# Memory layer: 32 rounds with momentum and weights stacked on partitions, silu on ScalarE, and the read taken behind the update

### Which function is being tuned?

```python
D = 32; CHUNK = 64; LR = 0.1; GRAD_SCALE = 0.1; MAX_GRAD_NORM = 1.0; EPS = 1e-06
def _mem_loss(p, k_t, v_t):
    pred = jax.nn.silu(k_t @ W1.T) @ W2.T
    return jnp.sum((pred - v_t) ** 2)
def step(carry, xs):                       # one token
    Sm, Wm = carry
    gt, et, tt, at = xs
    Sm = et[:, None] * Sm - tt[:, None] * gt
    Wm = (1.0 - at[:, None]) * Wm + Sm
    return ((Sm, Wm), Wm)
for c0 in range(0, S, CHUNK):
    g = _grad_fn(W_state, k[:, sl], v[:, sl]) * GRAD_SCALE
    gn = jnp.maximum(jnp.linalg.norm(g, axis=-1, keepdims=True), EPS)
    g = g * jnp.minimum(MAX_GRAD_NORM / gn, 1.0)
    (S_state, W_state), Wtraj = jax.lax.scan(step, (S_state, W_state), xs)
    h = jax.nn.silu(jnp.einsum('btd,btod->bto', q[:, sl], W1t))
    outs.append(jnp.einsum('bto,btpo->btp', h, W2t))
```

### What was edited?

The state becomes `tt_T`: momentum on partitions 0 to 31 and weights on 32 to 63, three blocks of 32 columns (first matrix, second matrix, second matrix turned). The 64 tokens' clipped factors `tt_Z` are written on partitions 64 to 127 of the same tile, so that one product over 128 partitions gives old state times decay plus the tokens' updates; `tt_L` holds the decays above and the keys or factors times rates below. A read is one product of the same kind with `tt_R`, and another with `tt_m2`. ScalarE computes `Silu` and `Tanh` instead of `Sigmoid`. The DMAs per round go; `tt_L` is filled once per 512 tokens. The whole read of round n-1 stands inside round n. The entry work is reordered, and the input copies of two of the four groups go to VectorE.

```diff
         def tt_pe(pe):
...
             def prepare(n):
                 c, k = n // NC8 + 1, n % NC8
+                if n == 2:
+                    mean(2, 4)
+                if n == 10:
+                    mean(3, 4)
                 if c < NCH:
-                    if k == 0:
-                        mean_e(c, 4)
-                    if k == 1:
-                        mean_a(c, 5)
-                    if k == 2:
-                        tokens(c, 6)
                     if k == 3:
-                        rates(c, 4)
+                        tokens(c, 5, 0, 4)
                     if k == 4:
-                        key_query(c, 7)
+                        tokens(c, 5, 4, 8)
+                    if k == 5:
+                        key_query(c, 6, 0, 4)
+                    if k == 6:
+                        key_query(c, 6, 4, 8)
                 elif k < 4:
                     experts_turn(k)
...
+            def grad(n, p, ret):
+                c, s, h = n // NC8, tt_T[p], tt_H[p]
...
+                    pe.wait_ge(S("tt_w1"), n)
...
+                nc.tensor.matmul(PS[lo, 0, 0:MC], s[lo, 0:32], one(tt_c, lo, n), start=True, stop=True).then_inc(S("tt_zf"), 1)
+                nc.tensor.matmul(PS[tok, 0, 0:32], one(tt_c, lo, n), s[lo, 0:32], start=True, stop=True).then_inc(S("tt_zt"), 1)
...
+                pe.wait_ge(S("tt_hf"), n + 1)
+                nc.tensor.matmul(PS[lo, 1, 0:MC], s[lo, 32:64], h[lo, 64:128], start=False, stop=True, skip_group_check=True).then_inc(S("tt_pf"), 1)
+                nc.tensor.matmul(PS[tok, 1, 0:32], h[lo, 64:128], s[lo, 32:64], start=True, stop=True).then_inc(S("tt_pt"), 1)
                 if ret:
+                    ret(0)
...
+                pe.wait_ge(S("tt_dpf"), n + 1)
+                nc.tensor.matmul(PS[tok, 2, 64:96], tt_dpf[lo], s[lo, 64:96], start=True, stop=True).then_inc(S("tt_dh"), 1)
                 if ret:
                     ret(1)
...
+                if n < NM - 1:
+                    less_values(n + 1)
+                prepare(n)
                 if ret:
                     ret(2)
...
+                L = tt_L[:, n]
+                pe.wait_ge(S("tt_cl"), n + 1)
+                nc.tensor.matmul(PS[key, 6, 0:32], L[:, 0:64], s[:, 0:32], start=True, stop=True).then_inc(S("tt_u1"), 1)
+                pe.wait_ge(S("tt_dps"), n + 1)
+                nc.tensor.matmul(PS[key, 2, 32:64], L[:, 128:192], s[:, 64:96], start=True, stop=True)
+                pe.wait_ge(S("tt_hs"), n + 1)
+                nc.tensor.matmul(PS[key, 2, 0:32], L[:, 64:128], s[:, 32:64], start=True, stop=True).then_inc(S("tt_u2"), 1)
+
+            def ret(n, p, j):
...
+                    nc.tensor.matmul(PS[lo, 3, 0:MC], s[:, 0:32], tt_R[:, n], start=True, stop=True).then_inc(S("tt_rz"), 1)
                 if j == 1:
                     pe.wait_ge(S("tt_rh"), n + 1)
+                    nc.tensor.matmul(PS[:, 3, 64:128], tt_H[p][lo], tt_hq[lo], start=True, stop=True).then_inc(S("tt_rkh"), 1)
                 if j == 2:
                     pe.wait_ge(S("tt_rm"), n + 1)
+                    nc.tensor.matmul(PS[lo, 3, 128:192], s[:, 32:64], tt_m2, start=True, stop=True).then_inc(S("tt_rout"), 1)
...
         def tt_act(act):
...
-            nc.scalar.preload_act_table_set("sigmoid_and_others")
+            nc.scalar.preload_act_table_set("silu_and_others")
...
+            def grad(n, p, ret):
+                act.wait_ge(S("tt_zf"), n + 1)
+                nc.scalar.activation(tt_H[p][lo, 64:128], PS[lo, 0, 0:MC], ACT.Silu).then_inc(S("tt_hf"), 1)
+                act.wait_ge(S("tt_zt"), n + 1)
+                nc.scalar.activation(tt_Z[p][tok, 64:96], PS[tok, 0, 0:32], ACT.Silu).then_inc(S("tt_ht"), 1)
+                nc.scalar.activation(tt_tanh[tok], PS[tok, 0, 0:32], ACT.Tanh, scale=0.5).then_inc(S("tt_tanh"), 1)
+                act.wait_ge(S("tt_pf"), n + 1)
+                nc.scalar.activation(tt_dpf[lo], PS[lo, 1, 0:MC], ACT.Copy).then_inc(S("tt_dpf"), 1)
+                act.wait_ge(S("tt_ht"), n + 1)
+                nc.scalar.activation(tt_j[0][tok], tt_Z[p][tok, 64:96], ACT.Square, scale=2.0, accum_out=tt_n[tok, 0:1]).then_inc(S("tt_sq"), 1)
                 if ret:
                     ret(0)
...
+                act.wait_ge(S("tt_u2"), n + 1)
+                nc.scalar.activation(tt_T[1 - p][key, 32:96], PS[key, 2, 0:64], ACT.Copy).then_inc(S("tt_w2"), 1)
...
         def tt_dve(dve):
...
+            def grad(n, p, ret):
...
+                prepare(n)
+                dve.wait_ge(S("tt_tanh"), n + 1)
...
+                nc.vector.scalar_tensor_tensor(out=tt_A[tok], in0=tt_tanh[tok], scalar=1.0, in1=z[tok, 64:96], op0=ALU.subtract, op1=ALU.mult).then_inc(S("tt_A"), 1)
+                dve.wait_ge(S("tt_A"), n + 1)
+                nc.vector.tensor_tensor(tt_B[tok], tt_tanh[tok], tt_A[tok], ALU.subtract).then_inc(S("tt_B"), 1)
+                dve.wait_ge(S("tt_pt"), n + 1)
+                nc.vector.tensor_tensor(z[tok, 32:64], PS[tok, 1, 0:32], tt_vt[tok, n], ALU.subtract).then_inc(S("tt_dpt"), 1)
...
+                nc.vector.tensor_tensor_reduce(tt_j[1][tok], z[tok, 32:64], z[tok, 32:64], tt_n[tok, 0:1], 1e-10, ALU.mult, ALU.add, tt_n[tok, 1:2]).then_inc(S("tt_n1"), 1)
...
+                nc.vector.scalar_tensor_tensor(out=z[tok, 0:32], in0=tt_B[tok], scalar=1.0, in1=PS[tok, 2, 64:96], op0=ALU.add, op1=ALU.mult).then_inc(S("tt_dz"), 1)
...
+                nc.vector.tensor_tensor_reduce(tt_j[2][tok], z[tok, 0:32], z[tok, 0:32], tt_k2[tok, n:n + 1], tt_n[tok, 1:2], ALU.mult, ALU.add, tt_n[tok, 2:3]).then_inc(S("tt_n2"), 1)
...
                 if ret:
                     ret(1)
                 dve.wait_ge(S("tt_clip"), n + 1)
+                nc.vector.scalar_tensor_tensor(out=tt_T[p][tok, 0:96], in0=tt_n[tok, 3:4].broadcast_to([MC, 96]), scalar=0.1, in1=z[tok], op0=ALU.min, op1=ALU.mult).then_inc(S("tt_cl"), 1)
...
+                prepare_late(n)
+                dve.wait_ge(S("tt_u1"), n + 1)
+                nc.vector.tensor_copy(tt_T[1 - p][key, 0:32], PS[key, 6, 0:32]).then_inc(S("tt_w1"), 1)
```

More of the change, by code:

```diff
@@ L2034, in program @@
         NM = T // MC
-        tt_w = arena.f32(2 * 96)
+        tt_w = arena.f32(P + 96)
         tt_cw = arena.f32(6)
-        tt_mask = arena.f32(2 * P + 1)
-        tt_st = [arena.f32(6 * MD) for _ in range(2)]
+        tt_mask = arena.f32(P + NCH)
+        tt_T = [arena.f32(3 * MD) for _ in range(2)]
         tt_woT = arena.f32(P)
         tt_gw = arena.f32(P)
[L2041 to L2045, removed]
-        tt_ret = arena.f32(T)
[L2047 to L2056, removed]
+        tt_L = arena.f32_3(NM, 6 * MD)
+        tt_vt = arena.f32_3(NM, MD)
+        tt_R = arena.f32_3(NM, MC)
+        tt_RR = arena.f32_3(NM, MC)
+        tt_X = arena.f32(T)
+        tt_Y = arena.f32(T)
+        tt_ret = arena.f32(T)
+        tt_H = [arena.f32(2 * MC) for _ in range(2)]
+        tt_Z = [arena.f32(3 * MD) for _ in range(2)]
+        tt_tanh, tt_A, tt_B = arena.f32(MD), arena.f32(MD), arena.f32(MD)
+        tt_j = [arena.f32(MD) for _ in range(3)]
+        tt_dpf = arena.f32(MC)
+        tt_n = arena.f32(4)
         tt_hq = arena.f32(MC)
-        tt_hab = arena.f32_3(2, MC)
         tt_m2 = arena.f32(MC)
-        tt_wn = arena.f32(3 * MD)
+        tt_neg = arena.f32(MD)
+        tt_nth = arena.f32_3(8, NCH)
+        tt_ec = arena.f32_3(NM, 2)
+        tt_k2 = arena.f32(NM)
+        tt_kk = arena.f32_3(8, MD)
         tt_mhalf = arena.f32(1)
-        tt_rs = [arena.f32(2 * MD) for _ in range(2)]
         tt_eps = arena.f32(1)
-        tt_G = arena.f32(T)
         tt_xp = arena.f32(T + 3)
         tt_c = arena.f32(T)
+        tt_th, tt_spl = arena.f32(CH), arena.f32(CH)
         tt_gate = z_xc
         tt_e, tt_a = z_sq, z_std
[L2070 to L2073, removed]
         tt_q0 = tt_gate
@@ L2108, in of, with one @@
             return slice(NC8 * c, NC8 * (c + 1))
-        tok = slice(0, MC)
+        def one(buf, rows, n):
+            return buf[rows, n * MC:(n + 1) * MC]
         def tt_sp(sp):
             sp.dma_start(tt_w, d["tt_w"]).then_inc(S("tt_kvq_in"), 16)
-            sp.dma_start(mo_ar1, d["mo_ar1"]).then_inc(S("mo_ar_in"), 16)
[L2114 to L2120, removed]
-                sp.dma_start(t, d["mo_" + n]).then_inc(S("mo_w_in"), 16)
[L2122 to L2136, removed]
@@ new lines, in tt_sp @@
+            sp.dma_start(tt_woT[lo], d["tt_woT"]).then_inc(S("mo_w_in"), 16)
+            for t, n in ((mo_bm1, "bm1"), (mo_w1, "w1"), (mo_b1, "b1"), (mo_ar2, "ar2"), (mo_w2, "w2"), (mo_bm2, "bm2")):
+                sp.dma_start(t, d["mo_" + n]).then_inc(S("mo_w_in"), 16)
+            for c in range(NCH):
+                sp.wait_ge(S("tt_decay"), c + 1)
+                for b in range(1, 3):
+                    sp.dma_start(tt_L[key, of(c), 2 * MD * b:2 * MD * (b + 1)], tt_L[key, of(c), 0:2 * MD]).then_inc(S("tt_decay_in"), 16)
@@ L2138, in tt_rounds, with projected @@
+            at_early_sp(sp)
```

(126 more changed lines are left out.)

439 lines of the change are left out of this document (181 added, 258 removed).

### What did one profiled run look like?

The page is one execution under the profiler, slowest core; times in us unless marked ns, Lnnn a source line. Parts: engine busy times, 40 slices in busy tenths (PEclk is TensorE's granted clock), DMA queues, the critical chain, the costliest instruction groups (busy, mean ns, idle before and its releaser), DMA issues.

```text
span 4153.0 us, 122676 instructions
## 1 busy us (share of the span) xinstructions
PE 3728.4 (90%) x50710; PEld 2050.7 (49%) x50710; DVE 3081.7 (74%) x5283; ACT 2546.8 (61%) x3806; POOL 1266.8 (31%) x1098
## 2 busy tenths in 40 slices
PE   6789999999999999977898999999998798999998
PEld 2355555555555555545644555555554233333333
DVE  7798988888989888945645676666666776777772
ACT  6466666666666666644335565655554476767775
POOL 0566656655656666612100000000002021111121
PEclk8899999999999999986569999999999799999999
DMA  2122222223222222211000000000001311111100
GB/s 72 36 69 78 70 61 80 72 62 85 68 80 68 66 78 75 65 33 34 23 27 3 4 4 4 4 3 4 4 7 37 95 21 21 20 21 20 25 2 11
DMA packets 85555, 167.52 MB, mean 40 GB/s; under 512 B 23353, under 2 KB 37385, under 8 KB 83745
## 3 DMA queue, kind: packets, MB, share of 16 engines
q1 hardware_dynamic: 84769, 158.84, 14.7%
q10 hardware_dynamic: 223, 0.61, 0.1%
HBM read 40.93 MB, written 8.52 MB: 12 GB/s over the span
## 4 chain that ended last, share of the span: by engine, by line
PE 33%; issue 7%; DVE 7%; ACT 5%; POOL 0%; DMA 0%; ACTq 0%; DVEq 0%; POOLq 0%; SPq 0%
PE banks L1768 6%; PE banks L3087 5%; PE banks L1731 3%; ACT arena L3232 2%; PE banks L1749 2%; DVE arena L1938 2%; PE banks L3045 2%; PE banks L3061 2%; PE banks L1787 2%; DVE arena L1957 1%; DVE arena L3315 1%; ACT arena L1868 1%; PE banks L3065 1%; PE banks L3068 1%; PE banks L3049 1%
## 5 line engine op out<-in xcount | busy, mean ns | idle before, releaser
L3315 DVE TENSOR_REDUCE arena<-banks 128x2 f32<-128x1024 f32 x512 | 614.1, 1223 | 202.3 <-PE banks L3052 96.2
L3232 ACT ACTIVATE arena<-banks 128x1024 f32<-128x1024 f32 x512 | 521.3, 1024 | 221.1 <-PE banks L3068 104.4
L1428 POOL TENSOR_TENSOR arena<-arena 128x512 f32<-128x512 f32 x384 | 424.5, 1127 | 631.7 <-DVE arena L1311 624.2
L1432 POOL TENSOR_TENSOR arena<-arena 128x1024 f32<-128x1024 f32 x192 | 532.9, 2775 | 15.1
L1938 DVE CUSTOM_DVE_ANT_0 arena<-arena,banks 128x512 f32<-128x512 f32 (+3 forms) x640 | 361.8, 603 | 146.1 <-issue 141.0
L960 PE MATMUL banks<-arena 128*128 128x512 f32 x768 | 372.1, 629 | 26.8 <-issue 14.2
L1876 ACT ACTIVATE arena<-banks 128x512 f32<-128x512 f32 (+3 forms) x320 | 168.9, 528 | 340.0 <-PE banks L1750 338.9
L3087 PE MATMUL banks<-arena 128*32 128x256 f32 x4096 | 334.6, 393 | 18.6 <-issue 13.4
L1868 ACT ACTIVATE arena<-arena 128x128 f32<-128x128 f32 (+15 forms) x256 | 328.7, 1285 | 13.9 <-DVE arena L1950 9.6
L1731 PE MATMUL banks<-arena 64*128 64x512 f32 (+3 forms) x1280 | 320.8, 577 | 6.9 <-issue 4.7
L2020 POOL COPY arena<-arena 128x512 f32<-128x512 f32 x32 | 19.7, 615 | 1002.7 <-DVE arena L1964 1002.7
(11 more groups left out here) (464 smaller groups left out, 7731.6 us busy)
## 6 DMA issues: line engine op xcount, KB each, us to landing
arena<-arena SPq DMA_DIRECT2D x768, 64.0 KB
arena<-arena SPq DMA_DIRECT2D x96, 384.0 KB, 3.6
arena<-arena SPq DMA_DIRECT2D x96, 128.0 KB, 3.4
arena<-in_lf_wqkv SPq DMA_DIRECT2D x6, 1024.0 KB, 5.4
arena<-arena SPq DMA_DIRECT2D x8, 512.0 KB
arena<-features_k SPq DMA_DIRECT2D x30, 128.0 KB
arena<-features_q SPq DMA_DIRECT2D x15, 216.0 KB
arena<-in_lf_wqkv SPq DMA_DIRECT2D x6, 512.0 KB, 3.8
```

The lines of the kernel that those rows point to most:

```text
L1428: nc.gpsimd.tensor_tensor(r[:, :, e * H2:(e + 1) * H2], q[:, j, :, (1 - e) * H2:(2 - e) * H2], s[:, j, 1, e * H2:(e + 1) * H2].unsqueeze(1 ...
L1432: nc.gpsimd.tensor_tensor(a, a, lf_rb, ALU.add).then_inc(S("lf_rot" + x), 1)
L3232: nc.scalar.activation(bi_PT[n % 4], PS[:, 2 * bi_slot("S", n):2 * bi_slot("S", n) + 2].rearrange("p a b -> p (a b)"), ACT.Exp).then_inc(S ...
L3315: nc.vector.tensor_reduce(bi_max[j % 2][:, t, :, c], PS[:, 2 * slot:2 * slot + 2], AX.X, ALU.max).then_inc(S("bi_mx"), 1)
```

### How long did it take before?

| | |
|---|---|
| median of 3 runs | 4153.07 us (4151.57 to 4156.34) |
| profiled execution, its own time | 4154.81 us |
| its span | 4153.0 us |
| PE / PEld busy | 3728.4 us (90%) / 2050.7 us (49%) |
| DVE / ACT / POOL busy | 3081.7 us (74%) / 2546.8 us (61%) / 1266.8 us (31%) |
| rounds, first to last product of a round's start | 1912.65 to 2127.97 us |
| granted clock in 1968.00 to 2134.50 us | 0.50 |
| PE / DVE / ACT / POOL busy in those 166.50 us | 142.74 / 98.36 / 53.32 / 17.33 us |

### What did the forecast say?

The prediction took the rounds to be bound by latency, not by any engine. With 68 us less in the rounds and 5 us less in the entry, 4153 - 73 = 4080 us, range 4060 to 4104.

### Did it help?

Change in run time: -1.7%.

The kernel after took 4079.54 us (median of 4 runs, 4074.97 to 4086.55), the kernel before 4152.32 us. The ratio is 0.9828, 95% interval 0.9808 to 0.9847: 1.7% faster, about 71 us. A second series of both gave 0.9834 (0.9818 to 0.9851). The whole program scatters by some microseconds from run to run, so what follows is read from stretches of the profiles. All rows are of one layer, from its normalisation's first product to the next layer's.

What follows compares the result with a forecast made beforehand.

Steps and rivals of the forecast that it cites:

- the mechanism for rounds without preparation: In rounds without preparation: a string of small operations on four engines, each released by the one before; 6.45 us before.
- The length of a plain round: A round without preparation after the change: its chain of products, ScalarE, VectorE, GpSimd steps and hand-overs takes about 4.2 us.
- The missing term: In each round: the read was said to run beside the chain, outside the 4.2 us counted.
- What preparation costs: In the rounds: 20 us allowed for the experts' turn in four rounds and convolutions, scans and masks delaying VectorE.
- no engine binds the rounds: In the 32 rounds: they are bound by latency, not by any engine.
- The rounds in sum: All rounds: 32 x 4.2 + 20, about 154 us instead of 222, 68 us less.
- its 5 us: In the entry: loses the first features' DMA and much packing, keeps projections, softplus and expert logits; 5 us less.
- The way to the other side: In every round: silu and tanh share no table, two 1.28 us loads add 82 us, total 4162 us; chance of slower 0.04.

### Why was the prediction right?

The forecast was 4080 us and 4079.54 was measured. The direction was right, and so was the mechanism for rounds without preparation; the sum was right because terms that were off cancelled.

**The main cause.** The 32 rounds of the memory layer are a chain of small steps that wait for one another, and the change shortened it. With both kernels profiled twice, the rounds took 221.7 and 221.8 us before, 164.4 both times after, 57 of about 71 us. In a round without preparation (6.45 to 4.58 us) 1.08 us came off between the update's first product and the next round's first product, where a single product over stacked momentum and weights and one copy took the place of four products and three VectorE operations before the next round could start; 0.58 us came off ahead of the power and 0.21 behind it. Copying the new state only after all three update products gave 0.35 us per plain round and 11 us in the rounds back, with the same work. The silu part alone, put into the kernel before, was worth 0.24 us per round and 7.4 us in all. The DMAs per round were worth little: without them a plain round of the kernel before took 6.38 us instead of 6.45, and the kernel 4149.64 us against 4149.44. Momentum and weights stacked were not tried alone, so their own share is read from the rows. Nor is it told apart how much of the 1.08 us is the shorter chain and how much the fewer products: after the change TensorE's queue, from the update product to back-propagation, is free for only 0.05 us, and the chain through copy and silu is within about 0.1 us of it.

**The length of a plain round was forecast too small.** It was put at 4.2 us from four products, two ScalarE steps, five VectorE steps, the power and 0.5 us of hand-overs; it is 4.58. From start to start in the timeline after, four products take 1.80 us, two ScalarE steps 0.60, four VectorE steps 1.25 (there are four in series and not five, but the norm alone holds 0.40) and the power 0.58: 4.23 us, as forecast. The missing term is the read, which the forecast let run beside the chain: its first product stands 0.35 us ahead of back-propagation in TensorE's queue. Taking the read out gave only 0.16 us back, because VectorE then waited for ScalarE's square: the work beside the chain was not free, but within 0.2 us of it. Over 32 rounds this term was 12 us short.

**What preparation costs was about right, by a mechanism named only in part.** 20 us were allowed beyond plain rounds, for the experts' turn on TensorE in four rounds and for convolutions, scans and masks that delay VectorE. Measured between the first and the last power, 31 rounds took 159.75 us, 17.8 more than 31 times 4.58. The experts' turn made 4.8 of it (four rounds of 5.79 us). Nearly all the rest is TensorE's too: 9.0 in twelve prepared rounds of 5.33, in which it turns or multiplies four chunks for the next tokens, and 3.4 in two rounds of 6.26, into which the change puts one product of 2.07 us. VectorE's preparation is left with about 0.6. The limit in those rounds is TensorE's full queue at clock 0.50: with the power computed twice, a plain round grew by 0.62 us and a prepared one not at all, and with the read left out, VectorE's preparation unchanged, a prepared round fell from 5.33 to 4.42 us. So the forecast's words that no engine binds the rounds do not hold for these 18 of 31, and that the sum came out near 20 is in part luck.

**The rounds in sum: 68 us forecast, 57 measured.** The entry gave more than its 5 us: 39.3 and 40.7 us before, 33.0 and 32.0 after. The term was right to name the features' packing, but missed the order: the 32 small products of the expert logits took 7.00 us in the queue ahead of the keys' products, and now run, in 4.12 us, while ScalarE still computes the softplus. That is read from the rows and was not tried alone. Both stretches together gave 65 us. The two intervals of the ratio together span 62 to 80 us, and what lies between 65 and the medians' 73 is within what one kernel varies by: the stretch behind the rounds took 30.1 and 24.2 us in two profiles of the same kernel before. So the agreement to 1 us is luck: 11 us too many in the rounds stand against 2.5 too few in the entry, and the other 8 have no cause that was shown.

**The way to the other side did not come.** It was two table loads per round, if silu and tanh were in different tables. There is one load of 1.28 us ahead of the rounds and none in them. The Trainium skill ("ScalarE: Activation LUTs", section "Table sets: the hidden batching unit") says that the functions of one set share one load, and only a change of set needs another; the trace agrees, with silu and tanh alternating for 32 rounds behind a single load.

### What carries over to other kernels?

In a recurrence of small steps, count what lies in series from one state to the next: each operation there costs its latency and a hand-over every round. In plain rounds the stretch in which stacked operands let one product do decay and update gave 1.08 us, and copying first the block that the next round reads first 0.35 of it, while taking away the read beside the chain gave 0.10 before the change and 0.16 after. When a step is taken off the chain, look at what each engine has ahead in its queue: here the work beside the chain was 0.2 us behind. Where TensorE's queue is full it is the other way round: 0.6 us more on the chain cost nothing, and taking the read away gave 0.91 us. Doubling one step tells the two kinds of round apart.

### What was not expected of the hardware?

- The clock stayed at 0.50 (1.2 GHz) through the rounds, with PE shown busy for 158.35 of 164.40 us. One bfloat16 product of 512 columns more per round did not lift it (0.50). Three left it at 0.50 in most rounds but lifted it to 1.00 at 2066 to 2068 and 2080 to 2082 us, in two rounds with the experts' turn, and it fell back each time. The Trainium skill ("TensorE: Matmul & The Clock Gate", section "Part 1: The HAM clock gate") says that activity releases the throttle; here a row of small float32 products, shown as busy, did not.
- A 0.6 us delay put on GpSimd cost 0.62 us in a round with room in TensorE's queue and 0.00 us in one without.
- The same instructions behind the rounds took 24.2 or 30.1 us in two executions, with a granted clock of 0.54 in the first 5.5 us of the longer one and 0.72 in those of the shorter one.
